# Front of a scan: group weights split in place, first products ordered by the parts of the input, step sizes between the first taps

## The edit

- The group weights land in a tile of their own, `wbr` (they used to land in `CB`). Their high part is read in place as the upper two bytes of each fp32 word, and the low part, made by GpSimd, overwrites the lower two bytes. ScalarE's eight copies (`high_rows`) are gone.
- GpSimd makes group 0's low part ahead of the halving of `bcp`, and the parts of groups 1 to 3 after the input is split.
- Group 0's twelve matmuls (`earliest_rows`) are ordered by the parts of the input: each goes as soon as its part is there, and both halves end together.
- Groups 0 to 3 use banks 2, 4, 0, 4 (before 0, 4, 0, 4), so group 2's products no longer wait for group 0's taps.
- On VectorE the step sizes come between group 0's first and second tap, and the step decays ahead of group 1's taps; on ScalarE the softplus comes ahead of group 1's raw taps.
- One matmul instead of five keeps TensorE busy ahead of the products (`WARM`).
- `hth_done` is now counted in the front too, so later waits on it are two higher.

```diff
@@ -115,7 +115,8 @@
...
         csb = scan_sb("csb", [P, 2, S])
         csd = nc.dram_tensor("csd", (H, S), fp32, kind="Internal").ap()
-        wbs = scan_sb("wbs", [P, 2, G, 512], bf16)
+        wbr = scan_sb("wbr", [P, G, 512])
+        wbh, wbl = expert_halves(wbr[:, :, :])
         CB = scan_sb("CB", [P, G, TB, P])
...
@@ -157,8 +158,7 @@
...
         wm = yb[:, 0:2, :].rearrange("p a b -> p (a b)").rearrange("p (k n) -> p k n", k=KT)
         wme = yb[:, 4:8, :].rearrange("p a b -> p (a b)").rearrange("p (k n) -> p k n", k=KT)
-        wmr = wbs[:, 0].rearrange("p g n -> p (g n)").bitcast(fp32).rearrange("p (k n) -> p k n", k=KT)
-        wbf = CB[:, :, :, :].rearrange("p a b c -> p a (b c)")
+        wmr = wbr[:, 0:G // 2].rearrange("p g n -> p (g n)").rearrange("p (k n) -> p k n", k=KT)
         scb = ug[:, 0, 0:KT * P].rearrange("p (k n) -> p k n", n=P)
...
@@ -247,7 +247,7 @@
...
                  "dve_seq pool_seq act_seq xh_done tr_done hT_done hts_done "
                  "pre_p dtz_done pre_v csr_done d_csd e_dt ddt_done "
-                 "bcp_done wbs_hi wbs_done "
+                 "bcp_done wbs_done "
                  "c_proj c_raw c_step c_tanh c_th c_keys c_queries c_mm c_evac c_cbm d_chn "
...
@@ -263,13 +263,13 @@
...
         DRAIN = (6, 7, 5, 3)
-        GB = (0, 4)
+        GB = (2, 4, 0, 4)
         GATES = (18, 20, 22)
...
         TURNS = (0, 3, 6, 7)
-        WARM = (12, 5, 8, 20, 2, 20, 5, 10, 2, 12)
+        WARM = (12, 1, 8, 20, 2, 20, 5, 10, 2, 12)
         MARK = 2 * K
...
@@ -318,11 +318,11 @@
...
             sp.dma_start(wm, io["wmod"][0, :, :, 0:2 * D]).then_inc(q["d_wm"], 16)
             sp.dma_start(cst[:], io["cst"][:, :]).then_inc(q["d_cst"], 16)
-            sp.dma_start(wbf[:, 0:FIRST], io["wbc"][:, 0:FIRST]).then_inc(q["d_wbc"], 16)
+            sp.dma_start(wbr[:, 0:FIRST], io["wbc"][:, 0:FIRST]).then_inc(q["d_wbc"], 16)
             sp.dma_start(small[:], io["small"].partition_broadcast(P)).then_inc(q["d_small"], 16)
             sp.dma_start(wdt[:], io["wdt"]).then_inc(q["d_small"], 16)
             sp.dma_start(bcp[:], io["bcp"]).then_inc(q["d_small"], 16)
-            sp.dma_start(wbf[:, FIRST:G], io["wbc"][:, FIRST:G]).then_inc(q["d_wbd"], 16)
+            sp.dma_start(wbr[:, FIRST:G], io["wbc"][:, FIRST:G]).then_inc(q["d_wbd"], 16)
             for n in range(4):
...
@@ -485,7 +485,7 @@
...
                 return split_product(
-                    out, lambda a, kt: wbs[:, a, gq, (m * KT + kt) * P:(m * KT + kt + 1) * P],
+                    out, lambda a, kt: (wbh, wbl)[a][:, gq, (m * KT + kt) * P:(m * KT + kt + 1) * P],
                     lambda a, kt: hTs[:, a, kt, :])
...
@@ -506,10 +506,27 @@
...
                 if gq == 1:
                     pe.wait_ge(q["mods_done"], 1)
-                if gq > 1:
+                if gq > 2:
                     pe.wait_ge(q["c_step"], 6 * gq - 6)
                 for m in range(2):
-                    group_half(gq, m, bank[GB[gq % 2] + m][:, :]).then_inc(q["c_proj"], 1)
+                    group_half(gq, m, bank[GB[gq] + m][:, :]).then_inc(q["c_proj"], 1)
+
+            def earliest_rows():
+
+                w = lambda a, m, kt: (wbh, wbl)[a][:, 0, (m * KT + kt) * P:(m * KT + kt + 1) * P]
+                pe.wait_ge(q["wbs_done"], 1)
+                for kt in range(KT):
+                    pe.wait_ge(q["hth_done"], kt + 1)
+                    for m in range(2):
+                        for a in range(2):
+                            nc.tensor.matmul(bank[GB[0] + m][:, :], w(a, m, kt), hTs[:, 0, kt, :],
+                                             start=kt == 0 and a == 0, stop=False)
+                    pe.wait_ge(q["hts_done"], kt + 1)
+                    for m in range(2):
+                        last = nc.tensor.matmul(bank[GB[0] + m][:, :], w(0, m, kt), hTs[:, 1, kt, :],
+                                                start=False, stop=kt == KT - 1)
+                        if kt == KT - 1:
+                            last.then_inc(q["c_proj"], 1)
...
@@ -638,8 +655,7 @@
...
                 group_slot(s)
-            pe.wait_ge(q["hts_done"], 2)
-            first_rows(0)
+            earliest_rows()
             time_steps()
...
@@ -733,7 +749,7 @@
...
                                 pe.wait_ge(q["hts_done"], KT + kt + 1)
                             else:
-                                pe.wait_ge(q["hth_done"], KT - kt)
+                                pe.wait_ge(q["hth_done"], 2 * KT - kt)
                             for a in range(2 - low):
...
@@ -1079,17 +1095,10 @@
...
                                      scale=mods[:, L, 2 * (n % 2) + 1, ft:ft + 1]).then_inc(q[done], 1)
-            def high_rows(g):
-
-                act.wait_ge(q["d_wbc"] if g < FIRST else q["d_wbd"], 16)
-                nc.scalar.activation(wbs[:, 0, g, :], wbf[:, g, :], ACT.Copy).then_inc(q["wbs_hi"], 1)
-
             act.wait_ge(q["mods_done"], 1)
...
                 act.wait_ge(q["tr_done"], ft + 1)
                 modulated(0, ft, bank[ft][:, :])
-            for g in range(FIRST):
-                high_rows(g)
             act.wait_ge(q["d_small"], 48)
...
@@ -1144,7 +1153,7 @@
...
                 for m in range(2):
                     act.wait_ge(q["c_proj"], 2 * gq + m + 1)
-                    group_taps(gq, m, bank[GB[gq % 2] + m][:, :])
+                    group_taps(gq, m, bank[GB[gq] + m][:, :])
...
@@ -1275,15 +1284,14 @@
...
             act.wait_ge(q["bcp_done"], 1)
             first_rows(0)
+            softplus()
             first_rows(1)
-            softplus()
             first_tanh(0)
...
             first_evac(0)
             first_rows(3)
-            high_rows(FIRST)
             first_tanh(2)
...
@@ -1299,8 +1307,6 @@
...
             for s in range(1, H + 2):
                 scan_slot(s)
-                if s in (1, 3, 5):
-                    high_rows(FIRST + (s + 1) // 2)
                 if s == GATES[0] - 1:
...
@@ -1319,7 +1325,7 @@
...
                     if ft:
-                        act.wait_ge(q["hth_done"], 1)
+                        act.wait_ge(q["hth_done"], KT + 1)
                     modulated(1, ft, bank[ft][:, :])
...
@@ -1552,7 +1558,8 @@
...
                 dve.wait_ge(q["hT_done"], KT * n + ft + 1)
                 if n == 0:
-                    link(nc.vector.tensor_copy(hTs[:, 0, ft, :], hT[:, ft, :]))
+                    nc.vector.tensor_copy(hTs[:, 0, ft, :], hT[:, ft, :]).then_inc(q["hth_done"], 1)
+                    dve.wait_ge(q["hth_done"], ft + 1)
                 nc.vector.tensor_tensor(hTs[:, 1, ft, :], hT[:, ft, :], hTs[:, 0, ft, :], ALU.subtract)\
...
@@ -1647,12 +1654,14 @@
...
                 for d in (1, 2, 3):
+                    if gq == 0 and d == 2:
+                        step_sizes()
                     for m in range(2):
...
                         else:
                             dve.wait_ge(q["c_step"], 6 * gq + 2 * (d - 2) + m + 1)
-                        group_tap(gq, m, d, bank[GB[gq % 2] + m])
+                        group_tap(gq, m, d, bank[GB[gq] + m])
                 dve.wait_ge(q["c_step"], 6 * gq + 6)
...
@@ -1829,9 +1838,8 @@
...
             dve.wait_ge(q["bcp_done"], 1)
             first_taps(0)
-            step_sizes()
+            step_decays()
             first_taps(1)
-            step_decays()
             keys(0)
...
@@ -1914,7 +1922,7 @@
...
                 dve.wait_ge(q["hT_done"], KT + 1)
                 nc.vector.tensor_copy(hTs[:, 0, 0, :], hT[:, 0, :]).then_inc(q["hth_done"], 1)
-                dve.wait_ge(q["hth_done"], 2)
+                dve.wait_ge(q["hth_done"], KT + 2)
                 for ft in range(KT):
...
@@ -2171,16 +2179,17 @@
...
             for half in range(2):
                 row_roots(2 * half, 2 * half + 2)
+            def low_rows(g):
+
+                pool.wait_ge(q["d_wbc"] if g < FIRST else q["d_wbd"], 16)
+                nc.gpsimd.tensor_tensor(wbl[:, g, :], wbr[:, g, :], wbh[:, g, :], ALU.subtract)\
+                    .then_inc(q["wbs_done"], 1)
+
+            low_rows(0)
             pool.wait_ge(q["d_small"], 48)
             nc.gpsimd.tensor_scalar(bcp[:], bcp[:], 0.5, None, ALU.mult).then_inc(q["bcp_done"], 1)
-
-            def low_rows(g):
-
-                pool.wait_ge(q["wbs_hi"], g + 1)
-                nc.gpsimd.tensor_tensor(wbs[:, 1, g, :], wbf[:, g, :], wbs[:, 0, g, :], ALU.subtract)\
-                    .then_inc(q["wbs_done"], 1)
-
-            for g in range(FIRST):
+            pool.wait_ge(q["hts_done"], KT)
+            for g in range(1, FIRST):
                 low_rows(g)
             pool.wait_ge(d_wA[0], 16)
             nc.gpsimd.tensor_tensor(wAl[:, 0, :], wA[:, 0, :], wAh[:, 0, :], ALU.subtract)\
```

## The program it belongs to

```python
h = layernorm(x) * (1 + ca) + sa                      # 512 rows of 256
proj = h @ in_proj_w.T
gate, hbc, dt = split(proj, [I, I + CD])              # I = 32*128, CD = I + 2*8*128
hbc = silu(causal_conv4(hbc, conv_w) + conv_b)        # four taps per channel
hs, B, C = split(hbc, [I, I + G * N])                 # G = 8 groups of keys B and queries C
dt = softplus(dt + dt_bias)                           # step sizes, 32 heads
A_bt = -exp(A_log) * dt                               # decays
...                                                   # scan over 32 heads, gated, normalised, out_proj
x = x + ga * mixer_output
...                                                   # experts; second layer: attention, experts
```

## The kernel as it stood

| | us |
|---|---|
| median of 3 runs | 460.27 (459.61 to 490.38) |
| the profiled execution | 461.58, span of its slowest core 459.8 |
| spans of the 8 cores | 449.4 to 459.8 |
| busy: PE / DVE / ACT / POOL | 400.7 / 368.2 / 287.1 / 284.1 |
| granted TensorE clock, 10.0 to 23.0 us | 0.50 |
| granted TensorE clock, 24.5 to 30.0 us | 1.00 |
| granted TensorE clock, 34.0 to 38.0 us | 0.50 |
| granted TensorE clock, 50.0 to 60.0 us | 0.53 |

### One profiled run, no edit

One profiled execution on the slowest core, in us unless ns is written; L12 is line 12 of the kernel. 1 busy time (PEld: TensorE's weight loads), 2 busy tenths in 40 slices (PEclk: granted clock), 3 DMA queues, 4 the chain that ended last, 5 costly groups with the idle time before them and its releaser, 6 DMA issues.

```text
span 459.8 us, 8468 instructions; the slowest of 8 cores (449.4 to 459.8 us)
## 1 busy us (share of the span) xinstructions
PE 400.7 (87%) x2856; PEld 284.8 (62%) x2898; DVE 368.2 (80%) x765; ACT 287.1 (62%) x665; POOL 284.1 (62%) x294
## 2 busy tenths in 40 slices
PE   7769788889999997999889789997889999966687
PEld 4336666666766765776667567675645666736556
DVE  3297859799899897878877887888685897599666
ACT  1458699999888986786666467686203222486512
POOL 2514546987977975887765666885789654720700
PEclk9597689999999998999989898999999999998779
DMA  7801041232232144132128421220038000010000
GB/s 199 260 37 53 24 93 55 83 93 81 60 95 90 48 136 140 47 106 80 47 93 274 172 91 59 81 70 1 1 114 299 1 1 0 2 43 11 1 2 11
DMA packets 20282, 36.26 MB, mean 79 GB/s; under 512 B 3856, under 2 KB 9744, under 8 KB 19472
## 3 DMA queue, kind: packets, MB, share of 16 engines
q1 hardware_dynamic: 20240, 35.73, 25.0%
HBM read 35.33 MB, written 0.39 MB: 78 GB/s over the span
## 4 chain that ended last, share of the span: by engine, by line
PE 39%; DVE 31%; ACT 12%; issue 9%; DMA 4%; POOL 3%; SPq 1%; ACTq 0%; DVEq 0%
PE bank L481 14%; DVE u L1717 4%; ACT rel L1241 3%; PE bank L621 3%; PE bank L762 3%; DVE ug L1629 3%; DVE OH L2043 3%; DMA bcp<-in_bcp 2%; DVE yv L1743 2%; DVE xbuf L1706 2%; DVE gs L1701 2%; DMA wB<-in_wob 2%; PE bank L552 2%; PE bank L596 2%; PE bank L630 2%
## 5 line engine op out<-in xcount | busy, mean ns | idle before, releaser
L481 PE MATMUL bank<-hTs,wA 128*128 128x512 bf16 x353 | 88.5, 388 | 4.5 <-DVE u L1717 2.4
L1717 DVE SCALAR_TENSOR_TENSOR u<-bank,chn,u 128x511 f32<-128x511 f32 (+2 forms) x96 | 71.3, 743 | 1.4
L481 PEld LDWEIGHTS bank<-hTs,wA 128*128 128x128 bf16 x384 | 38.6, 101 | 40.2 <-issue 6.1
L2216 POOL TENSOR_TENSOR yb<-yv,gs 128x512 f32<-128x512 f32 x31 | 39.7, 1279 | 34.2 <-DVE yv L1743 29.4
L552 PE MATMUL bank<-wB,yb 128*128 128x256 bf16 x384 | 49.4, 278 | 0.3 <-issue 0.3
L2232 POOL TENSOR_TENSOR yb<-yb 128x512 bf16<-128x512 f32 x31 | 32.5, 1048 | 25.3 <-ACT ysq L1263 22.2
L621 PE MATMUL bank<-Mm,xbuf 128*128 128x128 f32 x256 | 37.0, 290 | 12.4 <-DVE yv L1743 10.7
L621 PEld LDWEIGHTS bank<-Mm,xbuf 128*128 128x128 f32 x256 | 32.4, 198 | 15.9 <-DVE xbuf L1706 8.5
L552 PEld LDWEIGHTS bank<-wB,yb 128*128 128x128 bf16 x384 | 37.6, 98 | 7.2 <-issue 0.8
L1241 ACT ACTIVATE rel<-csb,cs 128x128 f32<-128x128 f32 x128 | 41.2, 411 | 0.0
L2222 POOL TENSOR_TENSOR xbuf<-CT,Em 128x384 f32<-128x384 f32 x32 | 34.0, 1064 | 5.0 <-ACT Em L1238 5.0
(11 more groups left out here) (288 smaller groups left out, 963.4 us busy)
## 6 DMA issues: line engine op xcount, KB each, us to landing
wA<-in_win SPq DMA_DIRECT2D x32, 256.0 KB, 3.8
csb<-csd SPq DMA_DIRECT2D x32, 256.0 KB, 3.5
wB<-in_wob SPq DMA_DIRECT2D x8, 512.0 KB, 5.8
w<-in_w SPq DMA_DIRECT2D x2, 1664.0 KB, 14.7
CB<-in_wbc SPq DMA_DIRECT2D x2, 1024.0 KB, 11.4
w<-in_w SPq DMA_DIRECT2D x1, 2048.0 KB, 12.6
yb<-in_wmod SPq DMA_DIRECT2D x4, 256.0 KB, 9.4
wbs<-in_wmod SPq DMA_DIRECT2D x1, 1024.0 KB, 8.0
```

Source lines behind the costliest of these rows:

```text
L481: last = nc.tensor.matmul(out, wpart(a, kt), hpart(c, kt), start=n == 0, stop=n == 5)
L1717: nc.vector.scalar_tensor_tensor(out=u[:, n % 2, d:S], in0=bank[0][:, 0:S - d], scalar=chn[:, hid, 3 - d:4 - d], in1=u[:, n % 2, d:S], op0 ...
L2216: nc.gpsimd.tensor_tensor(yb[:, n % 8, :], yv[:, n % 2, :], gs[:, n % 4, :], ALU.mult)\
```

## Forecast, written ahead of the run

The front was taken as a serial chain, group 0's products waiting for GpSimd and the constants; about 4.6 us there and a 0.62 us ScalarE copy make about 5 us: 460.3 - 5 + 0.5 = 455.8 us, range 453.0 to 459.0.

## On the chip

The edit hardly moved the run time (-0.44%).

The changed kernel takes 456.45 us (median of 20 runs) against 458.42 us for the kernel before (20 runs). The ratio of the two is 0.9956 with a 95% interval of 0.9937 to 0.9974: 1.2 to 2.9 us gained, 2.0 at the centre. In the traced execution the slowest core's span is 453.3 us, and the device time 455.12 us.

What follows compares the result with a forecast made beforehand.

Steps and rivals of the forecast that it cites:

- no change beyond 2%: Whole kernel: chance 0.91 of a time within 2%, 0.07 for faster and 0.02 for slower by over 2%.
- 4.6 us were forecast at group 3's raw tap: End of the front: group 3's raw tap, at 41.20 us before, comes about 4.6 us earlier, and the scan with it.
- What bounds the front: Front: a serial chain; TensorE's first product (17.29 us) waits for GpSimd's low half, GpSimd for the constants; input complete at 14.54.
- Group 0 ends 3.9 us earlier, at 18.6 and not 22.5 us: Front, TensorE: group 0's products start at about 13.5 us and end at about 18.6 instead of 22.5, 3.9 us earlier.
- the new start: Front, TensorE: group 0's first product can start at about 13.5 us, where it started at 17.29 before.
- Twelve products at the half clock, 5.1 us: Group 0 on TensorE: input parts come at least as fast as twelve half-clock products use them, about 13.5 to 18.6 us.
- The order of the step sizes, 0.7 us more up to group 3's raw tap: Front: step sizes reach ScalarE at about 21.5 us, its work runs beside VectorE's taps; lead grows from 3.9 to 4.6 us.
- A ScalarE weight copy on the chain, 0.6 us: Scan: one of ScalarE's weight copies, 0.62 us on the chain, goes away.
- The scan keeps the lead, with its loads well ahead: Scan: slots paced by TensorE and VectorE, loads well ahead, keep the front's lead; some tenths may be lost to the clock.
- The strongest way to the other side: Front and first slots: shifted TensorE pauses prolong the half clock by 5 us, time about 461 us; slower by over 2%: 0.02.

## Looking back

### Why the prediction was right in direction and range, and too large in its gain

Stage times are starts of the same instruction, as means over the eight cores of one traced execution. "First head" is the instruction that makes the input of the scan's first head, "step product" the first matmul of the step sizes, right behind group 0's twelve products.

- **Time and range.** Forecast were 455.8 us, 453.0 to 459.0, and no change beyond 2%; measured were 456.45 us and a ratio of 0.9956. The forecast gain was 4.5 us (from 460.3), the measured one 2.0 us, 1.2 to 2.9. That the time came within 0.7 us is luck: 20 runs put the kernel before at 458.42 and not 460.3 us, and from there a gain of 4.5 us would have given 453.9. The gain was too large from the front on: 4.6 us were forecast at group 3's raw tap and 3.1 came (40.13 to 37.03 us).
- **What bounds the front: right.** The claim was that group 0's products waited for GpSimd, which waited for the step-size and tap constants before it made the weights' low part. In the kernel before it was so on six of eight cores; on the other two the input's last part came last. That the low part came late is the main cause of the gain. With it ahead of the constants and no ScalarE copies, and every other part of the change put back, the kernel took 0.9958 of the time of the kernel before, the whole measured gain. With it put behind the constants and behind the split of the input, and all else as changed, the first product went from 15.04 back to 17.72 us, as before, and the kernel took 1.0022, 3.0 us above the changed one. On four cores of that run GpSimd waited for the constants and on four for the input, so what the constants alone are worth is not measured.
- **Group 0 ends 3.9 us earlier, at 18.6 and not 22.5 us: the step that failed.** The mean over the cores went from 21.65 to 19.56 us, 2.1 us. Both ends were worked out on one core, the slowest. There the input's first cast started at 12.33 us (mean of the eight 13.97) and the products ended 0.7 us later than on the mean: TensorE waited 2.75 us between the complete input and the first product, and 1.3 us on the mean of the cores. On the mean the new start was 15.04, not 13.5 us. On three cores the input's first cast even took 0.98 to 1.07 us instead of 0.43, as GpSimd's new first subtraction ran at that time.
- **Twelve products at the half clock, 5.1 us: near as a size, but not a fixed one.** They took 4.5 us, nearly all at the half clock. The change cut the keep-warm matmuls from five to one, which I priced at nothing. With five put back the granted clock rose at about 16.3 instead of 19.1 us and the products took 3.0 us. Of that, only some tenths reached the first head. In the kernel before, also with five, the wait had left TensorE idle for 1.0 to 2.9 us behind them, and the clock rose at 19.5 us; with only the split in place kept it rose at 16.3 us and the products took 2.6 instead of 3.9 us. So part of what the early low part gave seems to be the clock.
- **The order of the step sizes, 0.7 us more up to group 3's raw tap: too small there, and partly lost at the scan.** From the step product to group 3's raw tap the mean fell by 1.0 us (18.5 to 17.5). With the order alone put back it was 19.0 us, so the order was worth 1.6 us there and the other parts cost 0.55. Up to the first head only 0.55 us were left of the 1.0. The 0.46 us between were lost where VectorE's keys started just after GpSimd's masking of the key-query products (`CB`) and took 1.39 instead of 0.69 us. That comes from a ScalarE copy that the change removed: with it, in three kernels, the mask is later and the keys run alone; without it, in seven traces, they don't. Alone in the kernel before, the new order brought the first head 1.65 us forward and the time stayed at 1.0021.
- **A ScalarE weight copy on the chain, 0.6 us: too large.** From the second to the 14th head the step went from 99.92 to 99.80 us. With eight copies put back the first head was not later (46.76 against 47.24 us); the time, 0.9974, does not resolve their worth.
- **The scan keeps the lead, with its loads well ahead: right in sum, wrong on the loads.** The lead was 2.64 us at the first head and 2.36 at the last, but not by standing still. It was 3.11 us at the 14th head, and the 14th to the 16th took 21.1 instead of 19.2 us, which gave back 1.9 us; from the 23rd to the 27th head 1.2 us came back. In the stage that gave it back VectorE waits for output weights behind a 1 MB load: 3.74 us on the mean, and 2.55 us even in the kernel before. In a second trace of the changed kernel the stage took 19.25 us and the lead grew from 2.97 to 3.79 us, so the change itself doesn't cause the loss.
- **The strongest way to the other side** was the half clock at the start of the scan. It did not come in the changed kernel (granted clock 1.00 from 48 to 60 us on all eight cores, in two traces). It did come on six of eight cores when the step order alone was changed, where the mean step to the second head was 11.10 instead of 9.55 us, and on two with the copies put back.

Open is what the parts beside the split are worth in the time. In the front they bring the first head 0.9 us further forward (48.13 to 47.24 us); the times, 0.9958 and 0.9956, show none of it. The kernel before with the low part ahead of the constants and its ScalarE copies kept was not run.

### What to carry to other kernels

Read a serial front on all cores before it is priced: one core's rows gave 3.9 us for a step that was worth 2.1, because TensorE's wait behind the complete input was anywhere from 0.05 to 2.75 us on different cores. On an engine that works in order, put the work that others wait for ahead of waits for late data; with group 0's low part behind two such waits the changed kernel lost 3 us, and the finer orderings around it could not be resolved in the time. When a wait is removed, see what it kept alive or kept down, such as the granted clock.

### What the runs showed of the hardware that was not expected

- GpSimd and VectorE, both reading SBUF tiles: the one that starts second seems to wait for the other's end and then to do its whole work. VectorE's keys, 0.69 us alone, took 1.39 us when a GpSimd mask had started 0.4 us before them; when they came 0.1 us ahead of it, the mask took 1.73 instead of 1.27 us. A ScalarE copy of 0.62 us earlier in the front, which delayed the mask by 0.35 us, decided which of the two it was.
- The same pause of TensorE, 2.05 us ahead of the scan's first gate product, was followed by the half clock on some cores and not on others: the 16 small matmuls behind it took 3.41 us on one core and 1.84 on another of the same execution. Over all ten traces the pause is 2.04 to 2.39 us long in the three kernels with the ScalarE copy, and the clock fell on 9 of their 24 cores; it is 1.81 to 2.03 us in the seven traces without the copy, and the clock fell on none of their 56 cores. No run changed the pause alone, so that it decides isn't shown.
- Where nothing waits for a load, slots of the scan repeat within 0.04 us across cores and kernels (7.65 us from the 18th to the 19th head in all ten traces), so single traces resolve tenths there that 20 timed runs, at 0.2%, don't.
